# An eight-core attention kernel: SyncE's stores and loads reordered, the maximum pass's lead built up over four stages, the first maxima placed by two engines

## The chip, the cores and the metric

The kernel runs on the 8 cores of one Trainium2 chip (two dies, cores 0 to 3 and 4 to 7). The cores don't talk to each other: four share each of the two batch elements. The metric is the device time of one execution in microseconds, that of the slowest core.

## The reference

Four layers are added to x (2 x 1024 x 128, float32), each fed with a layer norm of x: attention A with a relative bias, a feed-forward layer, causal attention B, the feed-forward layer again.

```python
q, k, v = heads(x @ Wq + bq), heads(x @ Wk + bk), heads(x @ Wv + bv)   # 16 heads of 8
scores = jnp.einsum('bhid,bhjd->bhij', q, k) / jnp.sqrt(jnp.float32(dk))
rel_idx = pos[:, None] - pos[None, :] + (L - 1)
bias = rel_emb[:, rel_idx]          # rel_emb is 16 x 511; indices past its end take the last column
attn = jax.nn.softmax(scores + bias[None], axis=-1)
out = jnp.einsum('bhij,bhjd->bhid', attn, v)
```

Attention B is the same without bias, with a causal mask and an output projection. The feed-forward layer routes `cap = s_len // n_head` tokens to each of its experts; here s_len is 2 and n_head 16, so cap is 0 and what is left of it is its closing layer norm with gain and shift, of an input that is itself a layer norm of x.

## The kernel before, in words

Each core holds all 1024 tokens of its batch element. Attention A runs in 16 **stages** n = 0..15 (`NG`), one for each group g of four heads and each chunk c of 256 queries. Stages 0 to 7 alternate between chunks 0 and 1: g = n // 2, c = n % 2 (`place_of`). A stage has 16 **steps** (`NS`), two for each of 8 key blocks jb. A step is two 51-row bf16 matmuls of keys and queries into a ring of 3 PSUM banks, then a 128x512 exp on ScalarE. A far key block adds 12 bias matmuls of 128x512 (`add_far_bias`, from `hankel_p`) per pair of steps: four blocks in an even stage, two in an odd one. `weigh` multiplies with v; at the stage's end ScalarE copies the sum to `outT`.

The row maxima of the softmax come from a **maximum pass** that runs ahead: 16 **score units** per stage (`score_units`), each a 128x512 matmul that VectorE reduces, those of far keys after adding the `hankel` table. They go through 4 PSUM banks. When all 16 of stage n are reduced, `combine` (VectorE) gives the maxima, GpSimd splits them into three bf16 parts, a `maxima` unit on TensorE turns them, and they become rows 0 to 2 and 64 to 66 of `q2`. For n < 3 (`ON_CHIP`) ScalarE copies them there from PSUM (L968, twice, since the two halves lie on different partitions). From n = 3 on ScalarE copies them to `mx_rows` (L975), SyncE stores them to DRAM (L511), waits until they are stored and loads them into `q2` (L516, `turn_maxima`). Stage n's first step waits for them.

The order of everything is written out by `program()`: every engine walks the same list PROGRAM and takes its own items from it. Extras (units, combine, maxima, turn) are hung on a step's **slot** 0 to 15 of a stage. Units of stage n+1 fill the first slots of stage n, the first `EARLY` = 10 of stage n+2 the last ones. Stage 0 is the exception: it takes 13 units of stage 1 and 10 of stage 2; the 16 of stage 0 and 3 of stage 1 (`ahead`) come before it, in the start. GpSimd has work of its own hung on `combine` (`later_constants`).

SyncE issues all DMAs from one queue, in order. Rows of q and k in three bf16 parts go to DRAM (`store_rows`, L470) and come back in the layout of `q2` and `k2` (`load_k` L477, `load_q` L485), for g = 0 made on chip (`akrows`, `aqrows`), for g = 1 with early stores of their own, for g = 2, 3 with those named "k" and "q0". `load_bias` (L495) loads 1 MB of `hankel`, `load_bias_parts` (L504) 1.5 MB of `hankel_p`. Stages 4 and 5 use g = 2, and the first units of stage 4 run in stage 2.

## Time and profile before

| | us |
|---|---|
| median of 3 runs (344.46 to 351.6) | 344.64 |
| the profiled execution | 344.61 |
| its span on the slowest core (core 7) | 342.7 |
| spans of the eight cores | 335.0 to 342.7 |
| busy on core 7: TensorE / VectorE / ScalarE / GpSimd | 299.9 / 240.2 / 221.2 / 81.4 |

The page and every answer of the trace come from this one execution. Starts are counted from a core's first instruction. A timeline's row merges like instructions in a row. "Granted clock" is the share of 2.4 GHz that TensorE got: 1.00, or 0.50 for 1.2 GHz; between them it is a mean over a stretch. Matmul durations overlap in time, since the end of each is modelled. In an idle note, `[2.19 <-X]` means that the engine sat idle for 2.19 us and that X ended it; where X had long been done, it was something else.

### The profile page before, as it was taken

The numbers are of one execution on the slowest core, as the hardware profiler recorded it, in microseconds if no ns is written. First come the engines' busy times: TensorE is split into PE (matmuls) and PEld (weight loads), VectorE is DVE, ScalarE is ACT, GpSimd is POOL, SyncE is SP. The second block draws the span as 40 slices with busy tenths as digits, with TensorE's granted clock in tenths as the row PEclk, the third lists the DMA queues.
The fourth block names the chain that finished last, engine by engine and source line by source line (L and its number), as shares of the span: only waits on it lengthen the run. The fifth ranks groups of instructions, "written<-read, shape, count | busy, mean of one in ns | idle before, by whom it ended". The sixth has DMA issues, their size and how long they took to land.

```text
span 342.7 us, 8340 instructions; the slowest of 8 cores (335.0 to 342.7 us)
## 1 busy us (share of the span) xinstructions
PE 299.9 (88%) x3213; PEld 133.0 (39%) x3213; DVE 240.2 (70%) x597; ACT 221.2 (65%) x436; POOL 81.4 (24%) x174
## 2 busy tenths in 40 slices
PE   7886999969989989989989988998998899798982
PEld 2522233322333333333444432433542445255661
DVE  6568788752698598689798788889689222346762
ACT  4675648642668477585777985887776888502860
POOL 7267221480084010121514010103041000020000
PEclk9988599995999999999999999999998999999997
DMA  4535556394437100000031200000012000000000
GB/s 100 120 98 117 86 173 228 118 211 136 105 94 206 31 3 27 19 10 1 25 72 31 65 4 6 2 2 4 2 49 50 5 2 2 6 0 2 2 2 4
DMA packets 20856, 19.02 MB, mean 55 GB/s; under 512 B 2894, under 2 KB 17486, under 8 KB 20818
## 3 DMA queue, kind: packets, MB, share of 16 engines
q1 hardware_dynamic: 20818, 18.50, 21.6%
q8 instruction: 25, 0.41, 0.5%
q14 instruction: 13, 0.11, 0.1%
HBM read 14.25 MB, written 4.25 MB: 54 GB/s over the span
## 4 chain that ended last, share of the span: by engine, by line
PE 40%; DVE 26%; issue 15%; ACT 7%; DMA 6%; POOL 5%; POOLq 0%; SPq 0%; ACTq 0%; DVEq 0%
DVE row_max L1186 14%; PE work L753 10%; PE work L735 7%; PE work L714 6%; PE work L679 5%; DMA hankel<-rel_f_rows 4%; DVE work L1193 3%; ACT probs L994 2%; PE work L838 2%; DVE minus_bmax L1288 2%; DVE stats L1113 1%; PE work L850 1%; PE work L828 1%; DMA x<-in_L_attn_a_x 1%; PE work L648 1%
## 5 line engine op out<-in xcount | busy, mean ns | idle before, releaser
L994 ACT ACTIVATE probs<-work 128x512 f32<-128x512 f32 x256 | 142.4, 601 | 57.4 <-PE work L735 31.4
L1186 DVE TENSOR_REDUCE row_max<-work 128x1 f32<-128x512 f32 (+2 forms) x240 | 141.8, 630 | 36.5 <-PE work L679 36.0
L679 PE MATMUL work<-k,q 51*128 51x512 bf16 x256 | 86.1, 402 | 7.8 <-DMA q<-q_rows 3.1
L753 PE MATMUL work<-probs,v_aug 128*9 128x256 f32 x1024 | 82.0, 390 | 3.3 <-ACT outT L1001 2.8
L714 PE MATMUL work<-q,k 51*128 51x256 bf16 x512 | 83.7, 281 | 0.7 <-ACT q L968 0.7
L714 PEld LDWEIGHTS work<-q,k 51*128 51x128 bf16 x512 | 27.4, 96 | 65.0 <-ACT probs L994 34.7
L1288 DVE TENSOR_REDUCE minus_bmax<-work 128x1 f32<-128x256 f32 (+3 forms) x32 | 26.0, 818 | 17.5 <-PE work L829 13.0
L1434 POOL TENSOR_TENSOR x<-x,att 128x64 f32<-128x64 f32 x15 | 4.8, 319 | 126.1 <-DVE att L1216 112.9
L1193 DVE CUSTOM_DVE_ANT_1 work<-work,hankel 128x512 f32<-128x512 f32 (+2 forms) x48 | 26.6, 563 | 11.6 <-PE work L679 7.9
L735 PE MATMUL work<-hankel_p,ident_b 128*128 128x512 bf16 (+1 forms) x144 | 32.0, 361 | 0.0
L679 PEld LDWEIGHTS work<-k,q 51*128 51x128 bf16 x256 | 23.2, 94 | 19.8 <-DVE row_max L1186 7.2
L753 PEld LDWEIGHTS work<-probs,v_aug 128*9 128x9 f32 x1024 | 16.3, 88 | 32.8 <-issue 21.0
L1380 POOL TENSOR_TENSOR rstd<-var_eps,minus_half 128x2 f32<-128x2 f32 (+2 forms) x14 | 10.4, 745 | 66.8 <-DVE var_eps L1123 55.4
L1057 ACT ACTIVATE xT<-work,minus_bmax 128x256 f32<-128x256 f32 (+3 forms) x16 | 12.7, 794 | 14.8 <-DVE minus_bmax L1288 14.8
L828 PE MATMUL work<-k2b,q2b 128*128 128x512 bf16 (+1 forms) x48 | 14.5, 359 | 5.1 <-ACT xT L1057 1.7
L735 PEld LDWEIGHTS work<-hankel_p,ident_b 128*128 128x128 bf16 x144 | 12.6, 101 | 14.5 <-issue 6.8
L1057 ACT ACTIVATE xT_keys<-work,minus_bmax 128x256 f32<-128x256 f32 (+3 forms) x16 | 12.8, 800 | 6.4 <-DVE minus_bmax L1288 6.1
L875 PE MATMUL work<-k2b 128*128 128x512 bf16 x54 | 15.1, 444 | 1.7 <-POOL k2b L1463 1.7
L838 PE MATMUL work<-ident,xT_keys 128*128 128x128 f32 x80 | 12.0, 280 | 2.5 <-ACT xT L1057 1.4
L838 PE MATMUL work<-ident,xT 128*128 128x128 f32 x80 | 12.2, 285 | 0.5 <-ACT qk_f L1065 0.2
L838 PEld LDWEIGHTS work<-ident,xT_keys 128*128 128x128 f32 x80 | 8.7, 141 | 5.5 <-ACT xT L1057 2.3
L838 PEld LDWEIGHTS work<-ident,xT 128*128 128x128 f32 x80 | 8.9, 144 | 3.9 <-ACT xT L1057 0.9
(162 smaller groups left out, 332.2 us busy)
## 6 DMA issues: line engine op xcount, KB each, us to landing
hankel_p<-rel_p_rows SPq DMA_DIRECT2D x3, 1536.0 KB, 9.5
hankel<-rel_f_rows SPq DMA_DIRECT2D x4, 1024.0 KB, 13.9
q<-q_rows SPq DMA_DIRECT2D x14, 102.0 KB
k<-k_rows SPq DMA_DIRECT2D x6, 204.0 KB
kb_rows<-kq_parts SPq DMA_DIRECT2D x18, 64.0 KB, 2.0
k2b<-kb_rows SPq DMA_DIRECT2D x6, 192.0 KB, 3.6
k_rows<-parts SPq DMA_DIRECT2D x6, 128.0 KB
q_rows<-parts SPq DMA_DIRECT2D x6, 128.0 KB, 3.4
```

The costliest lines, as they stand in the source:

```text
L679: end(nc.tensor.matmul(ps[:, :], q2[rows, 2 * g + h // 2, q0:q0 + P], k2[rows, 2 * g + h // 2, HALF * kh:HALF * (kh + 1)], start=True, sto ...
L714: last = nc.tensor.matmul(dst[:, p], k2[rows, 2 * g + p, P * jb:P * (jb + 1)], q2[rows, 2 * g + p, W * c:W * (c + 1)], start=(p == 0), sto ...
L735: last = nc.tensor.matmul(dst[:, :, 0:P * blocks], ident_b[:, :], hankel_p[g % 2][:, r:GH:2, part, P * first:P * (first + blocks)], start= ...
L753: last = nc.tensor.matmul(acc[32 * h:32 * h + VW, 0:W], v_aug[:, jb, GH * g + h, :], probs[at % BUFS][:, r, W * p:W * (p + 1)], start=(jb ...
L828: nc.tensor.matmul(ps[:, k0:k1], q2b[c % 2][:, p, :], k2b[:, p, k0:k1], start=True, stop=True)
L838: last = nc.tensor.transpose(ps[:, P * jb:P * (jb + 1)], probs_b[p % 2][:, P * jb:P * (jb + 1)], ident[:, :])
L875: nc.tensor.matmul(ring[i % RING][:, :], zeros[:, 0:P], zeros[:, 0:HALF], start=True, stop=True)
L994: nc.scalar.activation(probs[at % BUFS][:, r, :], ring[s % RING][:, :], ACT.Exp).then_inc(exp_made, 1)
L1057: nc.scalar.activation(probs_b[p % 2][:, 0:keys], ps_of(unit)[:, 0:keys], ACT.Exp, bias=minus_bmax[:, c % 2, p:p + 1]).then_inc(unit_moved, 1)
L1186: last = nc.vector.tensor_reduce(maxima[:, kh:kh + 1], ps[:, 0:near], AX.X, ALU.max)
L1193: last = nc.vector.tensor_tensor_reduce(out=far, in0=far, in1=bias, scale=1.0, scalar=LOWEST, op0=ALU.add, op1=ALU.max, accum_out=maxima[: ...
L1288: nc.vector.tensor_reduce(minus_bmax[:, c % 2, p:p + 1], ps_of(unit)[:, 0:W * (c + 1)], AX.X, ALU.max, negate=True).then_inc(bmax_made, 1)
```

## The change

The stores of rows "k" and "q0" come before SyncE's wait for `rel_p_stored`, and k and q of g = 2 are loaded right behind `hankel_p` of g = 1. At maxima 1 follow, behind the q1 stores, `hankel` of g = 2, the later weights, and k and q of g = 3; at maxima 3 only `hankel` of g = 3 is left. The number of units done early is no longer 10 for all stages from 2 on (and 3 for stage 1) but 3, 5, 7, 9 for stages 1 to 4, then 10. So stages 0 to 3 carry 18, 18, 18 and 17 units (before 23, 16, 16, 16); combine and maxima of stages 1, 2, 3, 4 move from slots 9/13, 5/9, 5/9, 5/9 to 10/14, 10/14, 8/12, 6/10. From stage 4 on nothing changes. In the start the akrows for the far keys come before xT(1), 8 dummy matmuls of 128x512 come before maxima unit 0 and 3 behind it, and its lower rows are copied by VectorE (`mx_lower`) while ScalarE copies the upper ones.

```diff
--- before.py
+++ after.py
@@ -72,7 +72,7 @@
 WORK = 4
 BUFS = 3
 LAG = 1
-EARLY = 10
+EARLY = {1: 3, 2: 5, 3: 7, 4: 9}
 
 AT_STEP = {"ln_x": 7, "ln_keys": 9, "ln_done": 13, "yT": 17, "kq": 19, "vb": 21, "split": 19, "kstore": 23, "qrows": 27,
            "kload": 29}
@@ -109,6 +109,11 @@
     return next(unit for unit in score_units(n) if unit[4] == 1)
 
 
+def early(n):
+
+    return EARLY.get(n, 10)
+
+
 def cuts(piece):
 
     return [("remain", piece, 0), ("cast", piece, 1), ("remain", piece, 1)]
@@ -124,16 +129,16 @@
     for n in range(NG):
         s0 = NS * n
         if n + 1 < NG:
-            later = score_units(n + 1)[EARLY if n else 3:]
-            slots = min(len(later), 10)
+            later = score_units(n + 1)[early(n + 1):]
+            slots = min(len(later), 11)
             for i, unit in enumerate(later):
                 at(s0 + i * slots // len(later), unit)
             at(s0 + slots - 1, ("combine", n + 1))
             at(s0 + slots + 3, ("maxima", n + 1))
         if n + 2 < NG:
-            units, first = score_units(n + 2)[:EARLY], NS - EARLY
+            units = score_units(n + 2)[:early(n + 2)]
             for i, unit in enumerate(units):
-                at(s0 + first + EARLY * i // len(units), unit)
+                at(s0 + slots + (NS - slots) * i // len(units), unit)
         if n > 0:
             at(s0 + 4, ("turn", n - 1))
 
@@ -144,15 +149,15 @@
         for i, item in enumerate(attend_b(c)):
             at(s0 + B_FROM[c] + int(B_APART[c] * i) | 1, item)
     at(7, *cuts("q1"))
-    first, ahead = score_units(0), score_units(1)[:3]
+    first, ahead = score_units(0), score_units(1)[:early(1)]
     out = [("ln_in",), ("keysT", 0), ("xT", 0), ("ln_in_late",), ("k", 0), ("cast", "k0", 0), ("q", 0)]
     out += [("remain", "k0", 0), ("keysT", 1), ("cast", "k0", 1), ("remain", "k0", 1), ("remain", "q0", 0), ("cast", "q0", 1)]
     out += [("remain", "q0", 1), ("v", 0), ("k", 1), ("akrows", 0, 0), ("cast", "k1", 0), ("remain", "k1", 0)]
     out += [("aqrows", 0), ("akrows", 1, 0)] + first[:2] + [("cast", "k1", 1), ("remain", "k1", 1), ("aqrows", 1)]
-    out += [("tcast", 0, 0), ("tcast", 0, 1), ("tremain", 0, 0), ("tremain", 0, 1)] + first[2:5] + [("xT", 1)] + first[5:8]
-    out += [("akrows", 0, 1), ("akrows", 1, 1), ("tcast", 1, 0)] + first[8:10] + [("v", 1), ("tcast", 1, 1)]
+    out += [("tcast", 0, 0), ("tcast", 0, 1), ("tremain", 0, 0), ("tremain", 0, 1)] + first[2:5] + [("akrows", 0, 1)]
+    out += first[5:6] + [("akrows", 1, 1)] + first[6:8] + [("xT", 1), ("tcast", 1, 0)] + first[8:10] + [("v", 1), ("tcast", 1, 1)]
     out += [("tremain", 1, 0), ("tremain", 1, 1)] + first[10:13]
-    out += [("q", 1)] + first[13:] + [("combine", 0)] + ahead + [("maxima", 0)]
+    out += [("q", 1)] + first[13:] + [("combine", 0)] + ahead + [("warm", 8), ("maxima", 0), ("warm", 3)]
     behind = []
     for n in range(NG):
         for jb in range(NB):
@@ -350,6 +355,7 @@
         halves_spread = sem("halves_spread")
         y_by_scalar = sem("y_by_scalar")
         mx_placed = sem("mx_placed")
+        mx_lower = sem("mx_lower")
         consts_made = sem("consts_made")
         dve_consts = sem("dve_consts")
         rel_split = sem("rel_split")
@@ -557,11 +563,12 @@
             for j in range(3):
                 sp.dma_start(bass.AP(rel_p_rows.tensor, RPAD * j, [[3 * RPAD, H], [REL_COLS, REL // REL_COLS], [1, REL_COLS]]),
                              rel_p[:, j, :]).then_inc(rel_p_stored, 16)
+            store_rows("k", ("k0", "k1"), 2, GROUPS, slice(0, T))
+            store_rows("q0", ("q0",), 2, GROUPS, PIECES["q0"])
             sp.wait_ge(rel_p_stored, 48)
             load_bias_parts(1)
-            store_rows("k", ("k0", "k1"), 2, GROUPS, slice(0, T))
-            store_rows("q0", ("q0",), 2, GROUPS, PIECES["q0"])
-            load_later_weights()
+            load_k(2)
+            load_q(2, "q0", rows_loaded[2])
             for what, *args in PROGRAM:
                 if what == "maxima":
                     n = args[0]
@@ -569,10 +576,12 @@
                         turn_maxima(n)
                     if n == 1:
                         store_rows("q1", ("q1",), 0, GROUPS, PIECES["q1"])
-                    if n in (1, 3):
-                        load_k(n // 2 + 2)
-                        load_q(n // 2 + 2, "q0", rows_loaded[n // 2 + 2])
-                        load_bias(n // 2 + 2)
+                        load_bias(2)
+                        load_later_weights()
+                        load_k(3)
+                        load_q(3, "q0", rows_loaded[3])
+                    elif n == 3:
+                        load_bias(3)
                     elif GROUPS <= n < 2 * GROUPS:
                         load_q(n - GROUPS, "q1", later_loaded[n - GROUPS])
                 elif what == "step" and args in ([2, 0, 1], [4, 0, 1]):
@@ -698,10 +707,12 @@
                 c, g = place_of(n)
                 s = NS * n + 2 * jb + r
                 if jb == 0 and n < ON_CHIP:
-                    if r:
+                    if n == 0 and r:
+                        pe.wait_ge(mx_lower, 1)
+                    elif n == 0 or r:
                         wait_taken(pe, ("maxima", n))
                     else:
-                        pe.wait_ge(mx_placed, n + 1)
+                        pe.wait_ge(mx_placed, n)
                 elif jb == 0 and r == 0:
                     pe.wait_ge(mx_loaded, 32 * (n + 1 - ON_CHIP))
                 if s >= RING:
@@ -963,6 +974,11 @@
                 if n < ON_CHIP:
                     c, g = place_of(n)
                     wait_made(act, unit)
+                    if n == 0:
+                        nc.scalar.activation(q2[0:LEAD, 2 * g:2 * g + 2, W * c:W * (c + 1)],
+                                             ps_of(unit)[0:LEAD].rearrange("i (p t) -> i p t", p=2), ACT.Copy)\
+                          .then_inc(unit_moved, 1)
+                        return
                     for r, placed in enumerate((mx_placed, unit_moved)):
                         lead = slice(TILE * r, TILE * r + LEAD)
                         nc.scalar.activation(q2[lead, 2 * g:2 * g + 2, W * c:W * (c + 1)],
@@ -1203,6 +1219,14 @@
                     dve.wait_ge(mx_split, n)
                 ins = nc.vector.tensor_reduce(mx[:, :], row_max[:, n % 2, :, 0:kinds], AX.X, ALU.max)
                 ins.then_inc(mx_made, 1)
+
+            def place_lower_maxima():
+
+                unit = ("maxima", 0)
+                wait_made(dve, unit)
+                lead = slice(TILE, TILE + LEAD)
+                nc.vector.tensor_copy(q2[lead, 0:2, 0:W], ps_of(unit)[lead].rearrange("i (p t) -> i p t", p=2))\
+                  .then_inc(mx_lower, 1)
 
             def use_turn(unit):
 
@@ -1349,6 +1373,8 @@
                         remain(*item[1:])
                 elif what == "bscore":
                     max_b(item)
+                elif item == ("maxima", 0):
+                    place_lower_maxima()
                 elif item in UNIT and not by_scalar(item) and what != "kq":
                     {"keysT": use_keysT, "k": use_k, "score": use_score, "turn": use_turn,
                      "krows": use_krows, "bT": use_bT, "bturn": use_bturn, "project": use_project}[what](item)
```

## Rows read from the trace of the kernel before

**Rows 1.** The spans of the cores: core, span, mean granted TensorE clock.

```profile
core 6: 337.0 us, clock 0.970
```

**Rows 2.** Engine table of core 7; stretch, length, busy us (instructions) PE, PEld, DVE, ACT, POOL, clock, DMA.

```profile
35.84:55.76 19.92, 19.43 (x154) 6.71 (x150) 16.42 (x49) 11.83 (x23) 3.29 (x7) 0.85 0.54 142
...
69.19:92.45 23.26, 19.61 (x139) 6.25 (x139) 11.10 (x34) 9.55 (x19) 6.87 (x21) 0.78 0.62 147
92.45:105.62 13.17, 11.96 (x127) 4.61 (x127) 11.28 (x38) 9.34 (x19) 9.33 (x10) 1.00 0.44 99
105.62:120.83 15.21, 14.76 (x139) 5.62 (x139) 11.16 (x34) 9.43 (x20) 1.41 (x6) 1.00 0.40 124
```

**Rows 3.** Timeline of ScalarE, core 7: start, us, engine, line, op, out<-in, shapes, count, idle before.

```profile
34.13 1.20 ACT L968 ACTIVATE q<-work 3x512 bf16<-3x512 f32 x2 [3.78 <-PE work L692]
35.84 2.06 ACT L994 ACTIVATE probs<-work 128x512 f32<-128x512 f32 x4 [0.51 <-PE work L714]
...
104.26 1.09 ACT L994 ACTIVATE probs<-work 128x512 f32<-128x512 f32 x2 [0.31 <-PE work L714]
...
115.43 1.25 ACT L994 ACTIVATE probs<-work 128x512 f32<-128x512 f32 x2 [1.25 <-PE work L735]
```

**Rows 4.** The engine table of core 4, stage 0.

```profile
34.97:57.98 23.01, 22.66 (x154) 7.41 (x150) 16.63 (x47) 11.91 (x23) 3.32 (x7) 0.69 0.64 169
```

**Rows 5.** Timeline of TensorE, core 7, before stage 0.

```profile
33.51 0.58 PE L692 MATMUL work<-ident_b,mx_wide 128*128 128x128 bf16 x4 [2.19 <-DVE row_max L1186]
```

**Rows 6.** The waits of core 7, 60 to 100 us: total, times, longest.

```profile
DVE work L1193 <- DMA hankel<-rel_f_rows: 3.7, 1, 3.7
...
PE work L679 <- DMA q<-q_rows: 3.1, 1, 3.1
```

**Rows 7.** Timeline of SyncE's queue, core 7: the issues.

```profile
43.61 6.01 SPq L470 DMA_DIRECT2D k_rows<-parts  x6
...
56.93 4.80 SPq L470 DMA_DIRECT2D q_rows<-parts  x6
...
62.88 1.91 SPq L485 DMA_DIRECT2D q<-q_rows  x2
65.29 2.04 SPq L495 DMA_DIRECT2D hankel<-rel_f_rows  x1
```

**Rows 8.** The engine table of core 6: a stretch at half clock, stages 0 to 3.

```profile
23.60:30.40 6.80, 6.80 (x20) 2.97 (x18) 3.24 (x10) 3.86 (x5) 4.62 (x4) 0.50 0.18 51
37.84:57.77 19.93, 19.43 (x154) 6.71 (x150) 16.43 (x49) 11.84 (x23) 3.29 (x7) 0.84 0.65 193
57.77:71.20 13.43, 12.12 (x130) 4.77 (x130) 11.29 (x38) 10.24 (x20) 8.45 (x10) 1.00 0.56 139
71.20:86.60 15.40, 14.93 (x139) 5.53 (x139) 11.01 (x34) 9.44 (x19) 4.25 (x18) 1.00 0.51 125
86.60:100.90 14.30, 12.02 (x127) 4.61 (x127) 11.32 (x38) 9.37 (x19) 9.33 (x10) 1.00 0.46 117
```

**Rows 9.** The chain of work of core 7, 60 to 84 us: start, us, what.

```profile
65.29 14.78 DMA hankel<-rel_f_rows
```

**Rows 10.** The page's costliest groups: count, busy us, mean ns, idle before.

```profile
L735 PE MATMUL work<-hankel_p,ident_b 128*128 128x512 bf16 (+1 forms) x144 | 32.0, 361 | 0.0
```

**Rows 11.** Timeline of SyncE's queue, core 3.

```profile
91.46 0.30 SPq L511 DMA_DIRECT2D m_rows<-mx_rows  x1
96.09 0.61 SPq L516 DMA_DIRECT2D q<-m_rows  x2
...
120.34 0.30 SPq L511 DMA_DIRECT2D m_rows<-mx_rows  x1
121.69 0.61 SPq L516 DMA_DIRECT2D q<-m_rows  x2
```

**Rows 12.** Timeline of TensorE, core 3, start of stage 4.

```profile
97.80 0.28 PE L714 MATMUL work<-q,k 51*128 51x256 bf16 x1 [0.37 <-DMA q<-m_rows]
```

**Rows 13.** Timeline of VectorE, core 7, before the first far unit.

```profile
25.84 0.70 DVE L1193 CUSTOM_DVE_ANT_1 work<-work,hankel 128x512 f32<-128x512 f32 x1 [1.38 <-PE work L679]
```

## The prediction

> **What bounds the kernel now.** I first read the spans of the cores [rows 1]: the time is that of the slowest, core 7 with 342.7 us. Then I cut core 7's run into stages, stage n being one group of four heads against one chunk of queries (16 steps), each ended by ScalarE's copy to outT. The engine table of these stretches [rows 2] gives their lengths: stage 0 19.92 us, stage 2 23.26, stage 3 13.17, stage 4 15.21. Even stages carry more bias matmuls, so 15.2 is the pace of an even one, 13.2 of an odd one. Stage 0 is counted from its own first exp (35.84 in ScalarE's timeline [rows 3]), the others from the copy before them. Stage 4's first exp started at 104.26 and its copy ended at 120.83, so an undisturbed stage 0 would take 16.6 us.
>
> The same table says what sets the pace. In stage 4 TensorE is busy 14.76 of 15.21 us at full clock, in stage 3 11.96 of 13.17, with VectorE at 11.2 in both. Stage 0 has TensorE busy 19.43 of 19.92 but at a granted clock of 0.85, with VectorE at 16.42, because 23 score units (maximum pass ahead) were put into it. Stage 2 has 19.61 of 23.26 at 0.78. On core 4 stage 0 took 23.01 us at 0.69 [rows 4]. The clock falls from 2.4 to 1.2 GHz behind a gap: TensorE is idle 2.19 us before the maxima unit of stage 0 at 33.51 [rows 5], and at half clock right after.
>
> The waits [rows 6] name what breaks stage 2: 3.1 us for q rows and 3.7 us for the hankel table of the third group (g=2, n=4); the clock then falls as well. SyncE's queue [rows 7] says why they are late: row stores at 43.61, q1 stores at 56.93, q at 62.88, hankel at 65.29. So two things can be taken back: 23.3-15.2 = 8.1 us in stage 2 of core 7 and 19.9-16.6 = 3.3 us in its stage 0. Not every core has the first, so the slowest one without it decides: core 6, 337.0 us [rows 1], whose first exp is at 37.84, 2 us later than core 7's, and whose stages 0 to 3 took 19.9, 13.4, 15.4 and 14.3 [rows 8].
>
> **The change, part by part.**
>
> *Stores first, third group's rows at once.* The 12 row stores (6.0 us of issue for the six of k, about as much for q0) now stand before SyncE's wait for rel_p_rows, behind which they came at 43.61. That waiting time was free, so k and q of g=2 are asked for at about 44 instead of 62, and reach their readers (stage 2 slot 9, about 70) with over 20 us to spare. hankel for g=2 goes from 65.29 to about 52 (behind the q1 stores); even with the 14.78 us that it took to land [rows 9] it is there before the first far unit at about 72. Six weight loads and g=3's four row loads now stand behind it: readers come in stage 3 and later, so this costs nothing; without that cover each would be late by its landing. hankel_p(1), queued behind the stores, is read in stage 2: free. Gain: all stall, stage 2 of core 7 back to 15.2.
>
> *Lead over four stages.* Stages 0 to 3 get 18, 18, 18, 17 units instead of 23, 16, 16, 16: the same 71. VectorE's cost is 11.2/16 = 0.70 us a unit [rows 2], TensorE's 0.22, that of 512 columns in a row (32.0 us for 144 bias matmuls, [rows 10]). Stage 0: VectorE 16.4-3.5 = 12.9, no bound any more; TensorE at full clock 16.6+2x0.22 = 17.0. Stage 1 and 3: VectorE 11.3+1.4 = 12.7 of 13.2, TensorE +0.4: I take +0.5 (0 to +1.4, if VectorE sets the pace alone). Stage 2: +0.4.
>
> *Later maxima.* Behind maxima(3) SyncE stores and reloads rows before stage 3 may begin. It moves from slot 9 to slot 12. ScalarE's in-order queue puts the copy behind the exp of slot 12 (115.43 in stage 4's picture [rows 3]): copy at 116.0, store at 116.3. Store to reload takes 1.35 us on a quiet queue (120.34 to 121.69) and 4.6 behind a big load (91.46 to 96.09), both on core 3 [rows 11]; reload to first step takes 1.7 (96.09 to 97.80, [rows 12]). So the rows are there at 119.3 at best, 122.6 at worst, and stage 5 wanted them at 119.0 (its first exp, in stage 4's picture at 120.83-1.36, less half a us): 0.3 to 3.6 us late. I take 0.5, as the big load of stage 2, hankel_p, is asked for at its start, 12 us earlier (104.26 to 116.3 in that picture), and should be through. maxima(4) moves by one slot (0.9 us); before, that start was already 0.37 late [rows 12] behind g=3's hankel, which SyncE issues about as long before it now: 0.4 (0 to 3).
> The Trainium skill ("DMA: Bandwidth & Descriptors", Queues, rings and completion order) states that the descriptors of SyncE's transfers are consumed in ring order on each DMA engine and that a semaphore increment lands after the earlier writes. The trace agrees: 4.6 against 1.35 us. By that rule alone the worst end would hold whenever a table is in flight, some 3 us on top of the sum, which is rival (b).
>
> *Two engines place, warm matmuls.* ScalarE's two copies take 1.20 us together (34.13, [rows 3]); with VectorE taking the lower one (idle by then) the second copy's 0.6 us is saved. No row shows both engines on one bank; if they took turns the 0.6 would be 0, and I take 0.6. In the PSUM page of the Trainium skill (PSUM — Partial Sum Buffer, PSUM bank collisions raise a hardware error) two engines in different quadrants of one bank may work at once; no run here shows it yet. The 8 dummy matmuls stand where TensorE idles 2.19 us. At 0.22 each they take 1.8 us: covered. At half clock 3.5 us: 1.3 beyond the gap. The other 3 lie beside ScalarE's 0.6 us copy: 0.66, or 0.7 over at half clock. I take 0, and that they keep the clock up.
>
> *Order of the first units.* VectorE idles 1.38 us before the first far unit [rows 13], since the akrows of the far keys stand behind xT(1) on ScalarE (0.6 us). They now come before it. I take -1.0 (0 to -1.4).
>
> **Sum.** Per core: start -1.6, stage 0 -2.9, stage 1 +0.5, stage 2 to 15.2+0.4+0.5 = 16.1, stage 3 to 13.2+0.5+0.4 = 14.1. Core 7: 342.7-1.6-2.9+0.5-7.2+0.9 = 332.4. Core 6 (stages 2 and 3 from 15.4 and 14.3): 337.0-1.6-2.9+0.5+0.7-0.2 = 333.5, and it becomes the slowest. The profiled execution took 344.61 us, 1.9 above its span, and lies 0.03 below the median of 344.64. So 333.5+1.9 = 335.4 us, 2.7% less.
>
> **Rivals.** (a) *The clock still falls in or before stage 0 on some core.* For: core 6 was at 0.50 from 23.6 to 30.4 already [rows 8], which the warm matmuls come too late for. Against: they fill the one long gap. Price: stage 0's 2.9 us on core 6, so 338.3; on a core like 4, 23.0 instead of 17.0, so the same within 0.5. Chance 0.27. (b) *The stall moves to the maxima rows*: one start 3 us late, 336 to 338, and up to 341 if the clock falls as in stage 2. For: the 4.6 us row. Against: that load was still running when the rows were stored, and this one has 12 us. Chance 0.14. (c) *Slower than before*: the same place and mechanism, twice. Each round trip of 5 us or more makes TensorE idle over 3 us at the start of stages 3 and 4, and costs 4 plus some 3 us at 1.2 GHz, as core 7's stage 2 lost more than its waits: 14 us against 9.2 gained, 349 us. It decides from a sum of 9.2 on. Chance 0.04. (d) *More is saved*: earlier akrows keep the clock up on the cores that lost it at 23 us (core 6 -2 us): 332 to 333. Chance 0.10. (e) *The loads are late anyway* because bytes limit the queue, not its order: nothing gained in stage 2 of core 7, 342. Against: 13 to 18 us of lead. Chance 0.03. The forecast itself: 0.42, 334 to 337.
>
> The measurement can tell about 2% from no change: 337.7 and 351.5. Below 337.7 lie the forecast, (d), and part of (a) and (b): 0.66. Within: 0.31. Slower: 0.03. The range 332.0 to 341.0 leaves out (c), the end of (b) and some of (d).
>
> **What would show it.** Stage 2 at 15.5 to 16.5 us on all cores, without a wait for q rows or hankel; q and k of g=2 issued near 44; stage 0 near 17.0 at a granted clock of 1.0; first exp 1.6 us earlier; stage 3's first matmul waiting for m_rows under 1 us. The forecast falls if the clock stays at 0.5 behind the warm matmuls, or if the idle time for m_rows passes 2 us.

## The result, and the profile after

The changed kernel takes 347.96 us, the median of 7 runs; the kernel before took 344.8 us in 7 runs beside it. The ratio is 1.0094, with a 95% interval of 1.0065 to 1.0124: 0.9% slower, which is small but clear of no change, where I had forecast 335.4 us and 2.7% less. Each ratio below is to runs of the kernel before on the same chip and leaves out disturbed executions, while the times are medians of all executions (for e12, of the two undisturbed ones alone).

The spans of the cores of the profiled execution (348.73 us) come first, beside [rows 1]. Core 7 is still the slowest, the fastest is core 2.

```profile
core 2: 337.3 us, clock 0.985
...
core 7: 346.7 us, clock 0.961
```

The engine table of core 7, cut into stages 0 to 3 as in [rows 2]: stretch, length, then busy time and instructions of PE, PEld, DVE, ACT and POOL, then granted clock, DMA share and GB/s.

```profile
34.01:51.53 17.52, 16.81 (x148) 5.79 (x145) 13.27 (x39) 11.74 (x23) 3.88 (x8) 1.00 0.69 181
51.53:65.84 14.31, 14.09 (x132) 5.00 (x132) 12.45 (x39) 10.14 (x20) 4.11 (x8) 1.00 0.62 147
65.84:91.00 25.16, 16.70 (x139) 5.96 (x141) 12.34 (x35) 9.41 (x18) 8.64 (x22) 0.87 0.63 148
91.00:109.90 18.90, 18.83 (x132) 5.75 (x128) 12.35 (x37) 9.41 (x20) 9.33 (x10) 0.63 0.21 40
```

Stages 0 and 1 did nearly what the sum said: the first exp starts at 33.95 (35.84 before), stage 0 takes 17.52 us at full clock instead of 19.92, stage 1 14.31 instead of 13.4. Stage 2 takes 25.16 (23.26 before) and stage 3 18.90 (13.17). The balance of core 7: 342.7-1.9-2.4+0.9+1.9+5.7 = 346.9, against a span of 346.7. From stage 4 (15.2 us) on, the stages are those of before within 0.3 us.

What breaks stage 2 now? The waits of core 7 from 62 to 110 us, beside [rows 6] (total, times, longest). Kept are the largest ones of VectorE and ScalarE, and the one that carries the answer:

```profile
DVE row_max L1202 <- PE work L688: 19.8, 13, 10.0
...
ACT probs L1010 <- PE work L725: 16.6, 12, 9.4
...
PE work L725 <- DMA q<-m_rows: 8.4, 1, 8.4
```

The waits for q rows (3.1 us) and for the hankel table (3.7) are gone. In their place stands one of 8.4 us for `m_rows`: the row of maxima(3), stored to memory and reloaded into q for stage 3. VectorE's 10.0 us and ScalarE's 9.4 are TensorE's stop as these two see it. The chain that ended last shows the trip whole:

```profile
76.52 0.60 ACT probs L1010
77.29 9.47 DMA m_rows<-mx_rows
86.78 0.24 SPq L522
87.07 1.44 DMA q<-m_rows
88.55 0.40 PE work L725 x2
```

As predicted, the copy of mx_rows stood behind the exp of slot 12 and the store followed at once. From store to reload, though, it took 9.5 us, not 1.35 to 4.6 ([rows 11]). On cores 0 to 6 it was 9.6, 9.2, 5.9, 7.6, 5.8, 7.8 and 9.6 us. SyncE's own queue on core 7 shows what was ahead, beside [rows 7]:

```profile
52.11 7.75 SPq L476 DMA_DIRECT2D q_rows<-parts  x6
59.98 0.51 SPq L501 DMA_DIRECT2D hankel<-rel_f_rows  x1
...
67.12 0.84 SPq L483 DMA_DIRECT2D k<-k_rows  x2
68.00 3.74 SPq L491 DMA_DIRECT2D q<-q_rows  x2
71.78 2.88 SPq L510 DMA_DIRECT2D hankel_p<-rel_p_rows  x1
77.29 3.86 SPq L517 DMA_DIRECT2D m_rows<-mx_rows  x1
86.78 0.62 SPq L522 DMA_DIRECT2D q<-m_rows  x2
...
101.67 0.30 SPq L517 DMA_DIRECT2D m_rows<-mx_rows  x1
103.02 0.61 SPq L522 DMA_DIRECT2D q<-m_rows  x2
```

The reader is to see three things. `hankel` of the third group leaves at 59.98, where I had it at about 52, and `hankel_p`, which I had put at the start of stage 2 (65.84), leaves only at 71.78, since SyncE is still issuing what the change moved ahead of it. The issue of the small row store itself takes 3.86 us, against 0.30 us at 101.67 on an empty queue. And the next trip, at 101.67, takes 1.35 us. How much is ahead is told by the page's table of DMA issues (KB each, median us to landing):

```profile
hankel_p<-rel_p_rows SPq DMA_DIRECT2D x3, 1536.0 KB, 12.1
...
m_rows<-mx_rows SPq DMA_DIRECT2D x13, 6.0 KB
```

A row of 6 KB stands behind 1.5 MB that take 12.1 us to land. Then the clock. On core 7 TensorE stops at 80.2; the granted clock falls at 84.3, inside the stop, and stays at 1.2 GHz for 20.5 us, of which TensorE works in the last 16. In the page's slices of 8.7 us:

```profile
PEclk9999999998559999999989999999999999999998
```

That is the rest of the loss: stage 3 has TensorE busy 18.83 of 18.90 us at 0.63, instead of 11.96 of 13.17 ([rows 2]).

### The profile page after: what moved, and what is told of

It is laid out like the page before. It is cut to its first block, busy times and chain, and to the rows that moved or that the text cites. A ratio compares the mean times of both kernels' runs of the same rounds, so it can differ in the third digit from the quotient of the medians.

```text
span 346.7 us, 8362 instructions; the slowest of 8 cores (337.3 to 346.7 us)
## 1 busy us (share of the span) xinstructions
PE 303.0 (87%) x3224; PEld 133.7 (39%) x3224; DVE 241.2 (70%) x598; ACT 220.6 (64%) x435; POOL 81.3 (23%) x174
## 4 chain that ended last, share of the span: by engine, by line
PE 46%; DVE 21%; issue 15%; ACT 9%; DMA 4%; POOL 4%; SPq 0%; POOLq 0%; ACTq 0%; DVEq 0%
PE work L764 12%; DVE row_max L1202 11%; PE work L725 8%; PE work L688 7%; PE work L746 7%; ACT probs L1010 4%; DMA m_rows<-mx_rows 3%; DVE work L1209 2%; DVE minus_bmax L1312 2%; PE work L849 2%; PE work L861 1%; DVE stats L1129 1%; DMA x<-in_L_attn_a_x 1%; PE work L839 1%; PE work L774 1%
## 5 line engine op out<-in xcount | busy, mean ns | idle before, releaser
L1202 DVE TENSOR_REDUCE row_max<-work 128x1 f32<-128x512 f32 (+1 forms) x240 | 142.8, 631 | 46.4 <-PE work L688 46.0
L725 PE MATMUL work<-q,k 51*128 51x256 bf16 x512 | 86.3, 281 | 8.7 <-DMA q<-m_rows 8.4
L688 PE MATMUL work<-k,q 51*128 51x512 bf16 x256 | 82.8, 398 | 3.8 <-DVE row_max L1202 1.6
L725 PEld LDWEIGHTS work<-q,k 51*128 51x128 bf16 x512 | 28.7, 96 | 74.4 <-ACT probs L1010 36.6
L746 PE MATMUL work<-hankel_p,ident_b 128*128 128x512 bf16 (+1 forms) x144 | 30.6, 349 | 0.0
L688 PEld LDWEIGHTS work<-k,q 51*128 51x128 bf16 x256 | 22.4, 95 | 14.6 <-DVE row_max L1202 5.0
L1073 ACT ACTIVATE xT<-work,minus_bmax 128x256 f32<-128x256 f32 (+3 forms) x16 | 12.7, 796 | 14.1 <-DVE minus_bmax L1312 14.1
L839 PE MATMUL work<-k2b,q2b 128*128 128x512 bf16 (+1 forms) x48 | 14.1, 349 | 5.1 <-ACT xT L1073 1.7
L886 PE MATMUL work<-k2b 128*128 128x512 bf16 x65 | 16.9, 416 | 1.7 <-POOL k2b L1489 1.7
L746 PEld LDWEIGHTS work<-hankel_p,ident_b 128*128 128x128 bf16 x144 | 12.3, 99 | 14.3 <-issue 6.1
L886 PEld LDWEIGHTS work<-k2b 128*128 128x128 bf16 x65 | 6.7, 106 | 10.0 <-issue 2.9
## 6 DMA issues: line engine op xcount, KB each, us to landing
hankel_p<-rel_p_rows SPq DMA_DIRECT2D x3, 1536.0 KB, 12.1
```

What stands on the lines that cost most here:

```text
L688: end(nc.tensor.matmul(ps[:, :], q2[rows, 2 * g + h // 2, q0:q0 + P], k2[rows, 2 * g + h // 2, HALF * kh:HALF * (kh + 1)], start=True, sto ...
L725: last = nc.tensor.matmul(dst[:, p], k2[rows, 2 * g + p, P * jb:P * (jb + 1)], q2[rows, 2 * g + p, W * c:W * (c + 1)], start=(p == 0), sto ...
L746: last = nc.tensor.matmul(dst[:, :, 0:P * blocks], ident_b[:, :], hankel_p[g % 2][:, r:GH:2, part, P * first:P * (first + blocks)], start= ...
L839: nc.tensor.matmul(ps[:, k0:k1], q2b[c % 2][:, p, :], k2b[:, p, k0:k1], start=True, stop=True)
L886: nc.tensor.matmul(ring[i % RING][:, :], zeros[:, 0:P], zeros[:, 0:HALF], start=True, stop=True)
L1073: nc.scalar.activation(probs_b[p % 2][:, 0:keys], ps_of(unit)[:, 0:keys], ACT.Exp, bias=minus_bmax[:, c % 2, p:p + 1]).then_inc(unit_moved, 1)
```

## The experiments

**What delays the row of maxima.** Three theories stand in the expectations below. Theory Q: the row's store stands in the queue behind `hankel_p`, issued 5.5 us before it. Theory B: it waits for everything that the change moved ahead. Theory S: the three slots by which maxima(3) moved are the cause.

e1 issues `hankel_p` of the third group behind the row instead of ahead.

```diff
                     elif n == 3:
+                        load_bias_parts(2)
                         load_bias(3)
-                elif what == "step" and args in ([2, 0, 1], [4, 0, 1]):
-                    load_bias_parts(args[0] // 2 + 1)
+                elif what == "step" and args == [4, 0, 1]:
+                    load_bias_parts(3)
```

> The changed kernel, but the 1.5 MB load of hankel_p for the third group is issued behind the store and reload of maxima(3) instead of at the start of stage 2. Theory Q (in one in-order queue the 6 KB store of the rows stands behind the 1.5 MB load issued 5.5 us before it): store to reload falls from 9.5 us to 1.5 to 3, stage 3's first matmul waits under 2 us instead of 8.4, the clock stays up, stage 2 is 16 to 18 us instead of 25.2, and the kernel takes 336 to 339 us. Theory B (not this load, but all bytes asked for since 44 us are still running): store to reload stays above 5 us and the time above 343. Theory S (the three slots by which maxima(3) moved are the cause): no change, 347.

345.16 us, ratio 0.9968 (0.9923 to 1.0013). SyncE's queue of core 3:

```profile
69.26 3.36 SPq L491 DMA_DIRECT2D q<-q_rows  x2
79.23 0.30 SPq L517 DMA_DIRECT2D m_rows<-mx_rows  x1
81.61 0.62 SPq L522 DMA_DIRECT2D q<-m_rows  x2
82.28 0.39 SPq L510 DMA_DIRECT2D hankel_p<-rel_p_rows  x1
```

The store is issued in 0.30 us again, and the trip takes 2.4 to 4.6 us over the cores instead of 5.8 to 9.6. Still the start of stage 3 waits 1.6 to 4.6 us and the clock falls between 81 and 86 us on every core (stages 2 and 3: 18.0 to 21.4 and 16.0 to 20.3 us). Above the 1.3 us of a quiet trip (e9, next), the delay falls from a mean of 6.8 to 2.4 us. So `hankel_p` is about two thirds of it; k and q of g=3 and the weights hold the rest.

e9 moves these behind the reload too, so that nothing large is ahead of the row (the last hunk of e1's diff stays).

```diff
                         load_bias(2)
+                    elif n == 3:
+                        load_bias_parts(2)
                         load_later_weights()
                         load_k(3)
                         load_q(3, "q0", rows_loaded[3])
-                    elif n == 3:
                         load_bias(3)
```

> The changed kernel (ON_CHIP = 3) with hankel_p of the third group, the weights, and k and q of the fourth all behind the reload of maxima(3), so that behind hankel of the third group nothing stands ahead of the rows. Theory B (the rows wait for whatever was asked for before them): hankel is through by 75, store to reload is 1.3 to 1.5 us, stage 3's first matmul waits 0 to 1 us, stage 2 takes 16 to 17 us. The 3.6 MB that now follow at once delay the rows of stage 4 instead: store to reload there 5 us or more, a wait of 3 to 8 us at its start; 341 to 347 us in all. If the rows of stage 3 are late all the same, the trip through DRAM itself is too slow beside other cores' traffic.

351.84 us, 1.0173 (1.0125 to 1.0221). SyncE's queue of core 3, both trips:

```profile
78.96 0.31 SPq L517 DMA_DIRECT2D m_rows<-mx_rows  x1
80.32 0.62 SPq L522 DMA_DIRECT2D q<-m_rows  x2
...
92.26 2.72 SPq L501 DMA_DIRECT2D hankel<-rel_f_rows  x1
95.02 1.39 SPq L517 DMA_DIRECT2D m_rows<-mx_rows  x1
104.90 0.62 SPq L522 DMA_DIRECT2D q<-m_rows  x2
```

With nothing large ahead the trip of maxima(3) takes 1.28 to 1.36 us on all eight cores and stage 2 16.4 to 18.0 us. The same loads, now ahead of maxima(4), make that one 9.9 us on core 3 and 9.4 to 10.6 over the cores, and stage 3 takes 23.7 to 30.1 us. The delay goes with the loads: theory B. My expectation had the right mechanism and too small a price (a wait of 3 to 8 us, 341 to 347 in all): the start of stage 4 waits 9.7 to 16.1 us. The loads have to be somewhere, and the row of the next stage is stored only 16 us after the last one.

e2 takes the row of maxima(3) off the queue: its rows are placed on the chip by ScalarE, as those of maxima 0 to 2 are.

```diff
-ON_CHIP = 3
+ON_CHIP = 4
```

> The changed kernel with ON_CHIP = 4 instead of 3: the maxima of stage 3 are placed by ScalarE's two copies from PSUM like those of stages 1 and 2, without a trip through DRAM. Theories Q and B: stage 3's start no longer waits for a DMA, stage 2 takes 16 to 16.5 us, the queue's other loads are not touched, stage 4's start may wait for its own rows by 0 to 2 us; 334 to 338 us. Theory S: ScalarE's copies still come at slot 12, but it has nothing to store, so the same. If stage 2 stays near 25 us, another thing than the rows holds it (a bank, hankel_p).

336.31 us, 0.9723 (0.9665 to 0.9781), with spans of 331.7 to 333.6 on all cores. The engine table of core 3, its stages 2 and 3 (stages 0 and 1 are as in the changed kernel, 17.50 and 14.30 us):

```profile
65.60:82.70 17.10, 16.54 (x146) 6.18 (x144) 12.41 (x36) 10.41 (x21) 10.61 (x22) 1.00 0.74 175
82.70:96.30 13.60, 12.67 (x128) 4.89 (x128) 11.73 (x38) 9.39 (x20) 9.07 (x10) 1.00 0.48 129
```

The clock is full throughout, on all eight cores, and no wait for `m_rows` is left in stage 2. The copies still come at slot 12, so theory S is out. The whole loss was this one trip and the clock behind it.

**What the parts are worth.** e4 gives SyncE its old order back and keeps the lead and the start; e3 keeps the order and takes the old lead.

```diff
+            sp.wait_ge(rel_p_stored, 48)
+            load_bias_parts(1)
             store_rows("k", ("k0", "k1"), 2, GROUPS, slice(0, T))
             store_rows("q0", ("q0",), 2, GROUPS, PIECES["q0"])
-            sp.wait_ge(rel_p_stored, 48)
-            load_bias_parts(1)
-            load_k(2)
-            load_q(2, "q0", rows_loaded[2])
+            load_later_weights()
...
-                        load_bias(2)
-                        load_later_weights()
-                        load_k(3)
-                        load_q(3, "q0", rows_loaded[3])
-                    elif n == 3:
-                        load_bias(3)
+                    if n in (1, 3):
+                        load_k(n // 2 + 2)
+                        load_q(n // 2 + 2, "q0", rows_loaded[n // 2 + 2])
+                        load_bias(n // 2 + 2)
```

> The changed kernel with SyncE's order of before (row stores behind the wait, weights ahead of the q1 stores, the third and fourth group's rows and tables at maxima 1 and 3); the new lead, the warm matmuls and the two-engine placing stay. Theory Q: hankel_p is again issued behind hankel of the third group and ahead of the store of maxima(3) at slot 12, so the rows are late all the same, 6 to 9 us of wait at stage 3, and q and hankel of the third group may be 0 to 3 us late too: 345 to 350 us. If the new order of the queue were itself the harm: no wait for the rows, 337 to 340 us.

348.6 us, 1.0064 (1.0031 to 1.0097). The waits for transfers on core 3, from 62 to 125 us:

```profile
PE work L685 <- DMA q<-q_rows: 4.9, 1, 4.9
...
PE work L722 <- DMA q<-m_rows: 3.3, 2, 3.0
DVE work L1206 <- DMA hankel<-rel_f_rows: 2.3, 1, 2.3
```

Stage 2 takes 21.1 to 25.6 us on all cores, where the kernel before has 15.2 to 23.3: q rows and hankel come no earlier, so what stage 0 gained is waited for here, and waits for rows come on top (1.9 to 5.3 us over the cores). These are not where I expected them. Stage 3 waits for its rows by 0.2 to 0.7 us only, not 6 to 9; it is the trip of maxima(4), behind `hankel` of g=3, that takes 5.1 to 6.3 us. SyncE's queue of core 3 shows why:

```profile
66.89 1.22 SPq L510 DMA_DIRECT2D hankel_p<-rel_p_rows  x1
...
84.92 0.32 SPq L517 DMA_DIRECT2D m_rows<-mx_rows  x1
86.29 0.64 SPq L522 DMA_DIRECT2D q<-m_rows  x2
```

With `hankel_p` issued 18.0 us ahead of the store (16.6 to 18.9 over the cores), the trip is 1.3 to 1.8 us. A lead does clear the queue, if the load really has it.

```diff
-EARLY = {1: 3, 2: 5, 3: 7, 4: 9}
+EARLY = 10
...
-    return EARLY.get(n, 10)
+    return 3
...
-            later = score_units(n + 1)[early(n + 1):]
-            slots = min(len(later), 11)
+            later = score_units(n + 1)[EARLY if n else 3:]
+            slots = min(len(later), 10)
...
-            units = score_units(n + 2)[:early(n + 2)]
+            units, first = score_units(n + 2)[:EARLY], NS - EARLY
...
-                at(s0 + slots + (NS - slots) * i // len(units), unit)
+                at(s0 + first + EARLY * i // len(units), unit)
```

> The changed kernel with the lead of before (10 units early, 23 units in stage 0, maxima(2) and maxima(3) at slot 9); SyncE's new order, the warm matmuls and the two-engine placing stay. Theory S: the rows are stored 4.8 us earlier in stage 2, the wait at stage 3 falls to 8.4 - 4.8 = 3.6 us or less, 341 or less. Theory Q: hankel_p still goes out ahead of the store, so the landing moves little: the wait stays above 5 us, and stage 0 is 1 us longer or so with 23 units; 345 to 348 us.

345.61 us, 0.9981 (0.9947 to 1.0014): no gain from the new order either, with maxima(3) back in slot 9. On core 0 the store takes 4.20 us to issue and the row 10.0 us to come back (10.0 to 12.0 over the cores, with `hankel_p` issued 2.9 to 6.3 us ahead). It has more slack, and the wait is 4.0 to 6.8 us instead of 4.6 to 8.6:

```profile
71.69 3.72 SPq L510 DMA_DIRECT2D hankel_p<-rel_p_rows  x1
77.97 4.20 SPq L517 DMA_DIRECT2D m_rows<-mx_rows  x1
88.01 0.56 SPq L522 DMA_DIRECT2D q<-m_rows  x2
```

It also shows a stall that I had not looked for: with the 23 units in stage 0, the q rows of the second group come 2.9 us late there (core 0, `PE work L688 <- DMA q<-q_rows: 2.9`). They are asked for at 27.62, before the stores that the change moved (from 34.65 on), so the queue's order alone does not explain it. What has changed is that their reader comes earlier: the seventh exp of stage 0 starts at 38.25 here, at 41.57 on core 7 of the kernel before. What makes the rows take until 41 was not tested.

The last four take the parts apart without the row trip. e10 is the kernel before with `ON_CHIP = 4` and nothing else.

> The kernel before with ON_CHIP = 4 and nothing else. Its maxima(3) came at slot 9, and no stall for m_rows stood in its trace, so nothing is gained: ratio 1.00, 344 to 346 us; ScalarE's extra copy could cost 0.5. If ON_CHIP = 4 were by itself what makes the fast version fast: 336 to 338.

345.24 us, 0.9984 (0.9956 to 1.0012), stage 2 still 15.5 to 23.3 us. Stage 3 does fall to 13.2 us on all cores (13.2 to 14.5 before, where cores 0 to 6 waited 0.3 to 1.2 us for the rows of stage 4), but the slowest cores lose their time in stages 0 and 2. The row was not what bound the kernel before. Between this and e2 lies the whole change, without the trip that it spoils: 0.9984 against 0.9723, 2.6%.

e8 is e2 with SyncE's old order (the diff of e4).

> ON_CHIP = 4, the new lead and the new start, but SyncE's order of before. It tells what the new order of the queue is worth once no rows wait behind it. If it does what it is for: TensorE waits 2 to 5 us for q rows and VectorE 2 to 4 for hankel of the third group in stage 2, as in the run with the old queue and ON_CHIP = 3, and the kernel takes 340 to 343 us against 336.3. If the later score units alone cover these loads: 336 to 337.

342.09 us, 0.9900 (0.9859 to 0.9941). The waits on core 2 are again those for q rows (4.5 us) and hankel (2.0); stage 2 takes 19.0 to 24.8 us. The new order is worth 342.09-336.31 = 5.8 us once no row of maxima is behind it; beside the row (e4 against the changed kernel, 1.0064 and 1.0094 with overlapping intervals) it is worth nothing.

e12 is e2 with the old lead (the diff of e3).

> ON_CHIP = 4, the new queue and the new start, with the lead of before (23 units in stage 0, the second group's first units from slot 6 on). It tells what the new lead is worth once no rows wait. In the run with the old lead and ON_CHIP = 3, TensorE waited 2.9 us in stage 0 for q rows of the second group, lost the clock on five cores, and stage 0 took 19.4 to 24.9 us. If that stays: stage 0 at 19.4 to 25, stage 2 at 15.2 to 16, 339 to 343 us against 336.3. If the lead is worth nothing: 336 to 337.

340.33 and 340.36 us, 0.982 (0.9742 to 0.9897): 4.0 us more than e2 by the medians, though with two executions the intervals overlap. The cores show where that is. On core 2, which keeps its clock, stages 0 to 3 take 19.4, 13.4, 15.8 and 13.2 us, in e2 17.5, 14.3, 17.1 and 13.3, and its span is 331.9 against 333.2. On core 4 stage 0 takes 24.2: q rows of the second group late by 2.4 us, and the clock falls during that wait. Core 1 has the same wait (2.7 us), cores 3 and 6 a gap of 2.1 and 2.2 us at the same place that the trace puts down to VectorE. Cores 0 and 7 lose the clock for 6.8 us without such a gap: on core 0 TensorE is busy 0.73 and 0.54 us of the two us from 38 to 40, with VectorE at 1.00, and the clock falls at 41. Core 2 shows the same stretch and keeps its clock, so why it falls there stays open. The lead does not save work; stage 0 is 17.5 us on most cores with it (18.6 at most, in e2) and 19.4 to 24.2 without.

e7 is e2 without the 11 dummy matmuls.

```diff
-    out += [("q", 1)] + first[13:] + [("combine", 0)] + ahead + [("warm", 8), ("maxima", 0), ("warm", 3)]
+    out += [("q", 1)] + first[13:] + [("combine", 0)] + ahead + [("maxima", 0)]
```

> ON_CHIP = 4 and the rest of the change, without the 11 dummy matmuls around maxima unit 0. If they keep the clock up: all or nearly all cores fall to 0.5 at about 32 us for 7 to 17 us as before the change, stage 0 takes 19 to 20 us instead of 17.5, and the kernel 338 to 340 us. If the lighter stage 0 (18 units) was enough to keep it: 336.3, no change.

338.6 us, 0.9789 (0.9736 to 0.9842), 2.3 us more than e2. The two intervals overlap a little; it is the traces that show the cost on every core. TensorE on core 0 (start, length, operation, idle before):

```profile
31.83 0.59 PE L701 MATMUL work<-ident_b,mx_wide 128*128 128x128 bf16 x4 [2.18 <-DVE row_max L1202]
33.09 0.39 PE L725 MATMUL work<-q,k 51*128 51x256 bf16 x1 [0.68 <-ACT q L978]
```

Here is the 2.2 us gap of [rows 5] again; from inside or just behind it all eight cores run at 1.2 GHz for 6.8 to 10.2 us, and stage 0 takes 18.3 to 19.4 us. In the changed kernel, core 7, the dummies fill it and the clock stays:

```profile
29.99 1.90 PE L886 MATMUL work<-k2b 128*128 128x512 bf16 x8
32.25 0.38 PE L701 MATMUL work<-ident_b,mx_wide 128*128 128x128 bf16 x4 [0.35 <-issue]
32.47 0.81 PE L886 MATMUL work<-k2b 128*128 128x512 bf16 x3
```

**Further versions.** e6 also places maxima(4) on the chip (`ON_CHIP = 5`).

> The changed kernel with ON_CHIP = 5: the maxima of stage 4 are placed on chip too. With ON_CHIP = 4 stage 3 took 13.3 to 13.6 us and stage 4's start waited at most 0.3 us, so there is next to nothing left to take there; ScalarE's second copy costs up to 0.9 us in stage 3: 336 to 337.5 us. If the rows of stage 4 still cost something on the slowest core, 335 to 336.

335.54 us, 0.9677 (0.9618 to 0.9736), not to be told from e2: the intervals overlap.

e11 is e2 with VectorE copying the lower rows of maxima 1 to 3 as well, beside ScalarE's copy of the upper ones.

```diff
-            def place_lower_maxima():
-                unit = ("maxima", 0)
+            def place_lower_maxima(n):
+                unit = ("maxima", n)
+                c, g = place_of(n)
...
-                nc.vector.tensor_copy(q2[lead, 0:2, 0:W], ps_of(unit)[lead].rearrange("i (p t) -> i p t", p=2))\
+                nc.vector.tensor_copy(q2[lead, 2 * g:2 * g + 2, W * c:W * (c + 1)],
+                                      ps_of(unit)[lead].rearrange("i (p t) -> i p t", p=2))\
```

> ON_CHIP = 4 with the lower rows of maxima 1, 2 and 3 copied by VectorE beside ScalarE's upper ones, as the change does for maxima 0. ScalarE's 1.18 us of copies between two exps become 0.6: three times 0.6 off the path at most, of which TensorE's work hides part: stage 2 from 17.1 to 16.4 to 16.8, 335.0 to 336.0 us. If the two copies are hidden by TensorE anyway: 336.3, no change.

336.17 us, 0.9690 (0.9630 to 0.9749). On cores without a stall stages 0 to 2 fall to 17.1, 13.9 and 16.5 us (17.5, 14.3 and 17.1 in e2), 1.4 us in all. The time is as e2's. In the profiled execution (338.49 us, the longest of five) the slowest cores lose it: core 3 had the trip of maxima(4) at 4.1 us and stages 3 and 4 at 17.0 and 16.7, core 7 a stage 2 of 22.4.

```profile
88.84 0.32 SPq L517 DMA_DIRECT2D m_rows<-mx_rows  x1
92.95 0.64 SPq L522 DMA_DIRECT2D q<-m_rows  x2
```

e13 joins the two, e11 with `ON_CHIP = 5`.

> The run with both engines placing and ON_CHIP = 4, now with ON_CHIP = 5. On two cores of that run something was still late: the rows of stage 4 behind 3.6 MB (3.0 us on core 3), and GpSimd's split of maxima(3) behind its own wait for the q1 stores (core 7). ON_CHIP = 5 takes away the first alone: stages 0 to 3 at 17.1, 13.9, 16.5, 13.4 where nothing is late, and 334.5 to 336 us. If the second happens in most executions, no better than 336.2.

335.4 us, 0.9710 (0.9682 to 0.9737), the lowest median of all, but not to be told from e6 or e11. In the profiled execution (337.05, the longest of five) six cores have spans of 331.0 to 332.9. The slowest, core 2 (335.2, stage 2 of 20.2 us), shows what is next, in its waits from 64 to 86 us:

```profile
POOL parts L1532 <- DMA q_rows<-parts: 7.6, 1, 7.6
...
PE work L703 <- POOL mx_wide L1447: 2.1, 1, 2.1
```

GpSimd must not clear parts before the q1 row stores have read them. It waits 7.6 us for that, and the split of maxima(3) is queued behind the clearing; TensorE waits 2.1 us for it. The same wait (8.3 us) stands in e11's core 7. It was not tried by itself.

## Why the prediction was wrong

The step that failed is *Later maxima*. I took 0.5 us for the row of stage 3, with 0.3 to 3.6 as its ends, and the reason was that `hankel_p` "is asked for at its start, 12 us earlier (...), and should be through". Measured on core 7: issued 5.5 us ahead of the store, not 12, the row back after 9.5 us instead of at most 4.6, a wait of 8.4 us and then 5.3 us more lost at half clock (stage 3 at 18.9 against 13.6 in e2). The forecast had named its own sign: it falls if the idle time for m_rows passes 2 us. The mistake has two halves:

- I carried the lead of `hankel_p`'s issue over from the kernel before, though a part above it I had put six weight loads and four row loads ahead of it on the same queue. *Stores first* costed those at nothing because their readers come late. Their readers did; what was queued behind them did not. That claim, "so this costs nothing", is the second term that was wrong, and it is the same error.
- I bounded the trip by two rows of a queue less full, those of maxima(4) and maxima(6) on core 3, and did not read the trip that I was forecasting. The trace of the kernel before had it, on core 7:

```profile
67.39 1.25 SPq L504 DMA_DIRECT2D hankel_p<-rel_p_rows  x1
79.07 0.33 SPq L511 DMA_DIRECT2D m_rows<-mx_rows  x1
84.31 0.64 SPq L516 DMA_DIRECT2D q<-m_rows  x2
```

  With `hankel_p` 11.7 us ahead, the very lead that I counted on (and `hankel` at 65.29 before it), maxima(3)'s trip took 5.2 us, and 3.4 to 5.7 over the cores. In the prediction's picture that brings the rows at 116.3+5.2+1.7 = 123.2, an estimate of 4.2 us late instead of 0.5. So a lead of 12 us does not empty this queue; with 17 to 19 us, in e4, the trip is a quiet one. e1, e9 and e3 show a size that grows with the load ahead: 1.3 us with none, 2.4 to 4.6 with k, q and the weights, 5.8 to 9.6 with `hankel_p` as well, 9.4 to 12.0 with all of it asked for at once or `hankel_p` just ahead.

Rival (c) named the place, the mechanism and nearly the time (349 for 347.96), and had 0.04. It asked for two trips over 5 us; one of 9.5 was enough, while the next (stage 4) took 1.35. So that its time comes so close is in part luck. Rival (b) was the same stall at 3 us with 0.14. Together the mechanism had 0.18, on the ground that 12 us is long; [rows 9], where a smaller table took 14.78 us to land, already spoke against that. What I quoted of the Trainium skill ("DMA: Bandwidth & Descriptors", Queues, rings and completion order) pointed there: the descriptors of a queue's transfers are consumed in ring order on each DMA engine. The trace agrees, with 1.35 us against 9.5. The 3 us that I let it cost came from the 4.6 us row, not from what would be in the ring.

The other steps, by the runs:

- *Stall of q rows and hankel gone from stage 2*: right. Neither is in the waits, and e8 against e2 prices the order at 5.8 us of the slowest core. "Over 20 us to spare" was too easy a count: the queue is so full that SyncE needs 5.93 us to issue two q loads at 46.13 (1.19 at 24.73). From 20 to 75 us core 7 moved 7.9 MB before and 8.2 MB after (86, 230 and 156 GB/s against 153, 141 and 153, over 25, 15 and 15 us): more was asked for earlier, and by 75 us little more had come. Rival (e), bytes instead of order, is right to that extent.
- *Stage 0*: 17.5 us on all cores, predicted 17.0; it lies 2.4 below before on core 7, predicted 2.9. Rival (a) is out: in the profiled execution no core is at half clock from 20 us to the end of stage 0. But the undisturbed stage 0 of the old lead is 19.4 (e12), not 16.6. What I had put down to the clock was mostly the work of the 23 units.
- *Stages 1 and 2*: 14.3 and 17.1 (e2), predicted 13.9 and 16.1. In e12, with the old lead, they are 13.4 and, on six cores, 15.5. So the units moved cost 0.9+1.6 us, not 0.5+0.4. e11 takes 0.4 and 0.6 us of that back by halving ScalarE's copies.
- *Start*: first exp 1.9 us earlier on core 7, predicted 1.6. Warm matmuls: right in that they keep the clock, worth 2.3 us by the medians (e7). Rival (d) had a part too: cores 3, 6 and 7, which were at half clock for 3 to 7 us between 21 and 31 us before, are not in the profiled execution, and core 6's first exp comes 3.6 us earlier. In e4, e6 and e9 one or two cores still fall there, and the move of the akrows was not tried alone, so its worth stays open.
- *Slowest core*: I had core 6 at 333.5. With the trip gone (e2) core 6 is the slowest of the profiled execution, at 333.6, and the median 336.31 against 335.4 forecast. That is no proof of the terms, and in part luck: in the three other executions core 0 or core 2 is the slowest, core 6's stages 0 to 2 (18.6, 14.3, 17.1) were each forecast too short by 0.4 to 1.6 us, and stage 3 (13.3, not 14.1) and its first exp (34.4, not 36.2) give it back.

## What to carry over

When loads are moved ahead on an in-order queue, list all that is issued behind them, and give the smallest item with a waiting reader its price: here 6 KB cost 8.4 us and the clock behind it. Work out a transfer's start from the new queue, issue by issue and with the bytes ahead, not from its place in the old one. The remedy was not a better order but taking the small item off the queue: one constant turned +0.9% into -2.8%, though the same constant alone was worth nothing to the kernel before.

## What the runs showed of the hardware

- The issuing instruction itself lengthens when much is outstanding: the row store took 0.30 us on a quiet queue, 3.86 on core 7 of the changed kernel and up to 6.36 in e3 (core 5); two q loads 1.19 and 5.93. A long issue thus tells of a full queue before any wait does; a short one does not tell of an empty one (on core 2 of the changed kernel the store took 0.30 us and its trip 5.8).
- ScalarE and VectorE read different partitions of one PSUM bank at the same time, each at its own speed. Before, ScalarE took 1.20 us for both halves ([rows 3]). On core 7 after:

```profile
32.67 0.59 ACT L978 ACTIVATE q<-work 3x512 bf16<-3x512 f32 x1 [3.57 <-PE work L701]
```
```profile
32.67 0.69 DVE L1228 CAST q<-work 3x512 bf16<-3x512 f32 x1 [0.24 <-PE work L701]
```

The Trainium skill ("PSUM — Partial Sum Buffer", PSUM bank collisions raise a hardware error) allows this for different quadrants; the trace agrees, with both starting at 32.67.
